# Turn of the row maxima, query products and output products placed per attention layer

### What does this kernel compute?

```python
x = x + L0_attn(layernorm(x))        # 16 heads of 16, rotary q and k, biases
x = x + L0_xattn(layernorm(x), ctx)  # one head, tanh(We [q, k]) against v
x = x + L0_ffn(layernorm(x))         # top-1 routed LoRA experts, 256 -> 1024 -> 256
x = x + L1_attn(layernorm(x))        # 16 heads of 16, no biases
x = x + L1_xattn(layernorm(x), ctx)  # 16 heads of 16, masked
x = x + L1_ffn(layernorm(x))         # ternary weights, exact gelu, layer norm

# the attention in each 16-head layer
scores = q @ k.T / 4
probs = softmax(scores)              # per head, over 128 keys
out = (probs @ v).reshape(128, 256) @ Wout
```

### What does the change do?

Six things move; no operation is added or taken away.

- In the rotary layer `turn_maxima` is issued between the two triples of `scores` and not after them, and `shift_scores` comes directly after the scores, ahead of the transposes (first half) and of the first output products (second half).
- In the rotary layer VectorE takes the fourth maximum of the second half ahead of the scaled query.
- In the rotary layer ScalarE copies the high part of the transposed input after two of the four exponentials and not ahead of them.
- In the plain self layer the first three query products of group G + 2 go ahead of the coarse scores of the group's second sequence.
- In the plain self layer the first of two output projections is split: four products ahead of the shift, two after it.
- In the plain self layer VectorE makes the low part of the transposed input between the two low parts of the masked query, and not after them.

The cross layer keeps its order, and the residual add of `add_output` stays on VectorE.

```diff
@@ -102,11 +102,13 @@
             self.before.sem_ctx.close()
 
 
-def three_pass(pe, out, w_hi, w_lo, m_hi, m_lo, chunks, begins=True, ends=True):
+def three_pass(pe, out, w_hi, w_lo, m_hi, m_lo, chunks, begins=True, ends=True, products=None):
 
     last = None
     for k in range(chunks):
         for n, (w, m) in enumerate(((w_hi, m_hi), (w_lo, m_hi), (w_hi, m_lo))):
+            if products is not None and 3 * k + n not in products:
+                continue
             last = pe.matmul(out, w(k), m(k), start=(begins and k == 0 and n == 0), stop=(ends and k == chunks - 1 and n == 2))
     return last
 
@@ -742,6 +744,10 @@
     def normed_here(w):
 
         return not isinstance(w, int) or (1 if x_dram is None else 0) <= w < N
+
+    def self_ahead(w):
+
+        return not rope and not at(w)[0].cross
 
     def is_first(w):
 
@@ -969,16 +975,17 @@
                         high_k(G + 1, odd)
                 if inside(G):
                     take_rows(G, 0)
-                if normed_here(G + 2):
-                    lay, n = at(G + 2)
-                    lay.norm.act_high(act, n, FA, lay.xT_hi[parity])
-                    if x_dram is not None and is_first(G + 2):
-                        first.wt.prepare_act(act)
-                        first.wt.wait_in(act)
-                        act.wait_ge(constants.ready, 1)
-                if last_of(G):
-                    next_norm.act_high(act, 0, FA)
                 for j in range(NQ):
+                    high_at = NQ // 2 if rope else 0
+                    if j == high_at and normed_here(G + 2):
+                        lay, n = at(G + 2)
+                        lay.norm.act_high(act, n, FA, lay.xT_hi[parity])
+                        if x_dram is not None and is_first(G + 2):
+                            first.wt.prepare_act(act)
+                            first.wt.wait_in(act)
+                            act.wait_ge(constants.ready, 1)
+                    if j == high_at and last_of(G):
+                        next_norm.act_high(act, 0, FA)
                     if inside(G):
                         exp_step(G, 0, j)
                 if at_first(G, -1):
@@ -1233,6 +1240,11 @@
                     for j in range(NQ - 1):
                         max_step(G, b, j)
 
+            def low_x(w, par):
+
+                lay, n = at(w)
+                lay.norm.dve_low(dve, n, FA, lay.xT_hi[par], lay.xT_lo[par])
+
             def first_half(G, parity):
                 odd = 1 - parity
                 if inside(G):
@@ -1259,6 +1271,8 @@
                     else:
                         low_k(G + 1, odd)
                         low_q(G + 1, odd, 0)
+                        if normed_here(G + 2) and self_ahead(G):
+                            low_x(G + 2, parity)
                         low_q(G + 1, odd, 1)
                 if inside(G - 1):
                     invert((G - 1) * PAIR + 1)
@@ -1269,9 +1283,8 @@
                 piece(G, 1)
                 if rope and at_first(G, -1):
                     low_q(G + 1, odd, 1)
-                if normed_here(G + 2) and not (x_dram is None and at_first(G, -1)):
-                    lay, n = at(G + 2)
-                    lay.norm.dve_low(dve, n, FA, lay.xT_hi[parity], lay.xT_lo[parity])
+                if normed_here(G + 2) and not (x_dram is None and at_first(G, -1)) and not (inside(G + 1) and self_ahead(G)):
+                    low_x(G + 2, parity)
                     if x_dram is not None and is_first(G + 2):
                         for i in range(KC):
                             first.wt.dve_piece(dve, i)
@@ -1292,10 +1305,13 @@
 
             def second_half(G, parity):
                 odd = 1 - parity
+                if rope and inside(G):
+                    max_step(G, 1, NQ - 1)
                 if inside(G + 2) and at(G + 2)[0].scaled_q and not at_first(G, -1):
                     scaled_query(G + 2)
+                if not rope and inside(G):
+                    max_step(G, 1, NQ - 1)
                 if inside(G):
-                    max_step(G, 1, NQ - 1)
                     turn_values(G * PAIR)
                 piece(G, 4)
                 if x_dram is None and inside(G + 1) and not at(G + 1)[0].cross:
@@ -1413,6 +1429,8 @@
                 pe.wait_ge(max_ok, step(G, b, NQ - 1))
                 at_least(pe, exp_ok, step(G, b, 0))
                 for i in range(3 * KC):
+                    if rope and i == 3:
+                        turn_maxima(G, b)
                     for j in range(NQ):
                         s2_pass(b, j, par, i // 3, i % 3)
                 if at(G)[0].cross:
@@ -1420,6 +1438,8 @@
                         pe.wait_ge(mask_link, 7 + 2 * QH)
                     for j in range(NQ):
                         add_masks(S2[j], key_masks, j, False)
+                if not rope:
+                    turn_maxima(G, b)
 
             def turn_maxima(G, b):
 
@@ -1451,12 +1471,13 @@
                                          start=True, stop=True)
                     last.then_inc(av_full, 1)
 
-            def project(bank, wt, cols, hi, lo, parts=range(KC)):
+            def project(bank, wt, cols, hi, lo, parts=range(KC), products=None):
 
                 for m in parts:
                     wcol = slice(cols.start + m * P, cols.start + (m + 1) * P)
                     last = three_pass(pe, bank[:, m * TOK:(m + 1) * TOK], lambda k: wt.hi[:, k, wcol],
-                                      lambda k: wt.lo[:, k, wcol], lambda k: hi[:, k, :], lambda k: lo[:, k, :], KC)
+                                      lambda k: wt.lo[:, k, wcol], lambda k: hi[:, k, :], lambda k: lo[:, k, :], KC,
+                                      products=products)
                 return last
 
             def transposes(w):
@@ -1470,13 +1491,19 @@
                 pe.wait_ge(out_free, N - 2)
                 next_norm.pe_transpose(pe, 0, FA)
 
-            def queries(w, par):
+            def queries(w, par, part=None):
 
                 lay, n = at(w)
-                pe.wait_ge(lay.norm.lo_ok, n + 1)
-                if isinstance(n, int) and n == 0:
+                if part != 1:
+                    pe.wait_ge(lay.norm.lo_ok, n + 1)
+                if part != 1 and isinstance(n, int) and n == 0:
                     lay.wt.wait_split(pe, KC)
-                project(FA, lay.wt, WQ, lay.xT_hi[par], lay.xT_lo[par]).then_inc(q_full, 1)
+                x, begun = (lay.xT_hi[par], lay.xT_lo[par]), KC + 1
+                if part != 1:
+                    project(FA, lay.wt, WQ, *x, parts=(0,), products=range(begun))
+                if part != 0:
+                    project(FA, lay.wt, WQ, *x, parts=(0,), products=range(begun, 3 * KC))
+                    project(FA, lay.wt, WQ, *x, parts=(1,)).then_inc(q_full, 1)
 
             def keys(w, par, m):
 
@@ -1515,18 +1542,19 @@
                                          start=(k == 0 and n == 0), stop=(k == KC - 1 and n == 1))
                 last.then_inc(vo_full, 1)
 
-            def output(G, b):
+            def output(G, b, products=range(3 * KC)):
 
                 wt = at(G)[0].wt
-                pe.wait_ge(olo_ok, G * PAIR + b + 1)
-                if b == 0:
+                if products[0] == 0:
+                    pe.wait_ge(olo_ok, G * PAIR + b + 1)
+                if b == 0 and products[0] == 0:
                     pe.wait_ge(q_taken, min(G + 4, N) if isinstance(G, int) else G + 4)
                     if isinstance(G, int) and G + 3 >= N:
                         pe.wait_ge(out_free, G)
                     if last_of(G + 1):
                         pe.wait_ge(next_norm.lo_ok, 1)
                 last = three_pass(pe, FA[:, b * D:(b + 1) * D], lambda k: o_hi[:, b, k, :], lambda k: o_lo[:, b, k, :],
-                                  lambda k: wt.hi[:, k, WO], lambda k: wt.lo[:, k, WO], KC)
+                                  lambda k: wt.hi[:, k, WO], lambda k: wt.lo[:, k, WO], KC, products=products)
                 if b == PAIR - 1:
                     last.then_inc(out_full, 1)
 
@@ -1539,26 +1567,29 @@
                 odd = 1 - parity
                 if inside(G):
                     scores(G, 0, parity)
-                    turn_maxima(G, 0)
                 piece(G, 0)
+                if rope and inside(G):
+                    shift_scores(G, 0)
                 if normed_here(G + 2):
                     transposes(G + 2)
                 if last_of(G):
                     next_transposes()
-                if inside(G):
+                if not rope and inside(G):
                     shift_scores(G, 0)
                 piece(G, 1)
                 if at_first(G, -1):
                     fill(pe, consts, S2[0], 5 if x_dram is not None else 3)
                 if inside(G + 1):
                     values(G + 1, odd)
+                if inside(G) and inside(G + 2) and self_ahead(G):
+                    queries(G + 2, parity, 0)
                 if inside(G):
                     maximum_scores(G, 1)
```

(12 more changed lines are left out.)

### Where does the old version spend its time?

The page is one execution under the profiler, slowest core; times in us unless marked ns, Lnnn a source line. Parts: engine busy times, 40 slices in busy tenths (PEclk is TensorE's granted clock), DMA queues, the critical chain, the costliest instruction groups (busy, mean ns, idle before and its releaser), DMA issues. The chain is left out here.

```text
span 1272.4 us, 41371 instructions
## 1 busy us (share of the span) xinstructions
PE 1205.9 (95%) x15386; PEld 1051.7 (83%) x15386; DVE 1000.9 (79%) x2464; ACT 822.4 (65%) x1719; POOL 405.5 (32%) x606
## 2 busy tenths in 40 slices
PE   8999999899988999999889999999999998899997
PEld 7788887699878999999777888877777775689997
DVE  6999999656665555555599999989999999588885
ACT  4778777355654554455477878867777785366652
POOL 2333332232212122121211222212222222298884
PEclk9999999899997999999999999999999999999999
DMA  7000000031101000000201000000000000000000
GB/s 255 2 3 0 0 1 3 4 129 34 34 9 34 2 0 0 1 1 1 63 2 69 1 0 1 3 18 20 20 17 25 17 11 3 18 18 25 33 26 33
DMA packets 17189, 29.69 MB, mean 23 GB/s; under 512 B 3792, under 2 KB 8016, under 8 KB 16688
## 3 DMA queue, kind: packets, MB, share of 16 engines
q1 hardware_dynamic: 17072, 28.10, 6.8%
HBM read 23.90 MB, written 4.19 MB: 22 GB/s over the span
## 5 line engine op out<-in xcount | busy, mean ns | idle before, releaser
L1126 DVE TENSOR_REDUCE a_row_max<-a_S 128x4 bf16<-128x512 f32 x384 | 241.1, 679 | 30.3 <-PE a_S L1361 16.1
L842 POOL TENSOR_TENSOR all_odd_split<-a_o_cols,all_odd_split 128x256 fp32r<-128x256 f32 x96 | 71.6, 746 | 440.2 <-ACT all_odd_split L893 440.2
L882 ACT ACTIVATE a_probs<-a_S 128x512 f32<-128x512 f32 x384 | 198.1, 608 | 12.8 <-PE a_S L1436 12.7
L192 POOL TENSOR_TENSOR all_var_eps<-all_moments,all_ln_eps 128x2 f32<-128x2 f32 x96 | 25.1, 262 | 315.3 <-DVE all_moments L187 262.7
L888 ACT ACTIVATE a_max_rows<-a_S 128x128 bf16<-128x128 f32 x96 | 26.6, 277 | 131.5 <-PE a_S L1427 131.5
L1449 PE MATMUL a_AV<-a_probs,a_v_pad 128*32 128x128 f32 x3072 | 105.8, 278 | 0.8 <-ACT a_v_pad L941 0.4
L1370 PE MATMUL a_S<-a_qm_hi,all_odd_split 32*128 32x256 f32 x1536 | 94.1, 300 | 12.6 <-DVE a_row_max L1126 8.8
L1370 PEld LDWEIGHTS a_S<-a_qm_hi,all_odd_split 32*128 32x128 f32 x1536 | 69.8, 183 | 34.4 <-issue 18.6
L110 PE MATMUL c_OUT<-all_odd_split,c_h_hi 128*128 128x256 f32 x512 | 94.3, 282 | 0.9 <-DVE all_x_res L2091 0.9
L1449 PEld LDWEIGHTS a_AV<-a_probs,a_v_pad 128*32 128x32 f32 x3072 | 79.0, 111 | 15.3 <-issue 2.3
L2214 POOL TENSOR_TENSOR d_scaled_hid<-d_hid,all_odd_weights 128x512 f32<-128x512 f32 x64 | 81.4, 1291 | 7.5 <-ACT d_hid L2246 6.5
(11 more groups left out here) (308 smaller groups left out, 3735.5 us busy)
## 6 DMA issues: line engine op xcount, KB each, us to landing
all_cx<-in_ctx_turned SPq DMA_DIRECT2D x32, 256.0 KB, 2.7
out_x<-all_x_res SPq DMA_DIRECT2D x16, 256.0 KB, 2.0
all_x_res<-in_x SPq DMA_DIRECT2D x7, 512.0 KB, 8.2
b_routed_wi<-in_L_ffn_wi_W SPq DMA_DIRECT2D x1, 1024.0 KB, 5.3
b_routed_wo<-in_L_ffn_wo_W SPq DMA_DIRECT2D x1, 1024.0 KB, 7.4
all_even_weights<-in_L_ffn_W_fc SPq DMA_DIRECT2D x1, 1024.0 KB, 4.8
all_even_weights<-in_L_ffn_W_proj SPq DMA_DIRECT2D x1, 1024.0 KB, 6.9
a_a_raw<-in_L_attn_Wqkv SPq DMA_DIRECT2D x3, 256.0 KB, 3.5
```

The source lines that it names most:

```text
L842: pool.tensor_tensor(o_lo[:, b], o_cols[b][:], f32(o_hi[:, b]), ALU.subtract).then_inc(olo_ok, 1)
L882: act.activation(probs[:, b * NQ + j, :], S2[j][:], ACT.Exp, scale=DH ** -0.5).then_inc(exp_ok, 1)
L1126: dve.tensor_reduce(row_max[:, j, 0:QH], S1[j][:].rearrange("p (h k) -> p h k", h=QH), AXX, ALU.max).then_inc(max_ok, 1)
```

### What were the times without the change?

| | before |
|---|---|
| time, median of 3 runs | 1268.61 us (1265.56 to 1269.28) |
| the profiled execution | 1274.15 us, span 1272.4 us |
| TensorE busy | 1205.9 us, 95% of the span |
| TensorE weight loads | 1051.7 us, 83% |
| VectorE busy | 1000.9 us, 79% |
| ScalarE busy | 822.4 us, 65% |
| GpSimd busy | 405.5 us, 32% |
| row maxima (VectorE, L1126) | 384 of 679 ns |
| exponentials (ScalarE, L882) | 384 of 608 ns |
| score products (TensorE, L1370) | 94.1 us in all |
| coarse score products (TensorE, L1361) | 67.9 us in all |
| six output products of one sequence, start to start (self layer, 709.15 to 710.02) | 0.87 us |

### What was expected?

TensorE was taken to bound both changed layers, VectorE close behind, so only TensorE's waits could be won: 1268.6 less 5 us (rotary) and 3 us (self), about 1261 us, range 1253 to 1269.

### Faster or slower?

The kernel now needs 0.56% less time.

The kernel after takes 1259.3 us (median of 4 runs, 1258.36 to 1261.5) against 1267.62 us for the kernel before beside it (median of 4, 1265.56 to 1269.28): ratio 0.9944, 95% interval 0.9929 to 0.9959, so 5.2 to 9.0 us less by the interval and 8.3 us by the two medians.

A forecast was written before the change was run, and what follows sets the result against it.

The forecast's parts named there:

- 5 us were forecast for the rotary layer: Rotary layer: net 0.35 us less per group, over 14 groups 5 us; VectorE's 13.10 us leaves at most 0.6 us.
- 3 us for the plain self layer: Plain self layer: moved query and output products hide part of 2 x 0.3 us; net 0.2 us, over 14 groups 3 us.
- the start of the sum, 1268.6 us: Whole kernel: the time before the change, from which the forecast subtracted 5 and 3 us.
- the coarse scores take 0.64 us where 0.30 would do: Both layers: eight maximum-score products wait for exponentials to free their banks; 0.3 us counted, twice a group.
- the earlier shift and the exponentials ahead of the copy remove most of twice 0.3 us: Rotary layer: earlier shift, with exponentials ahead of the normalised input's copy, removes most of 2 x 0.3 us bank waits.
- the fourth maximum first removes 0.2 us: Rotary group, second half: taking the fourth maximum ahead of the query's scaling on VectorE removes 0.2 us before the turn.
- half the scores cover turn, row copy and return too little, and 0.23 us is lost twice: Rotary layer: half the scores, 0.45 us, cover turn, row copy and return, which used 0.68 us; 0.23 us lost twice.
- four output products cover 0.1 us too little: Plain self layer: four output products, 0.58 us, cover 0.1 us less than the 0.68 us used.
- the low part of the input is wanted sooner, at some cost: Plain self layer: the input's low part is wanted sooner, counted against the gain with no size of its own.
- The way to the other side: Rotary layer: TensorE waits 0.5 us each half, group grows 0.4 us, time 1274 us; slower by over 0.3% had chance 0.10.

### Why was the prediction right, and where its steps were not?

The forecast was 1261 us with a range of 1253 to 1269 and faster at 0.66; measured were 1259.3 us and 5.2 to 9.0 us less. The total and its two halves came out: 5 us were forecast for the rotary layer and its moves alone measured 4.6 us (interval 2.2 to 7.1), 3 us for the plain self layer and its moves alone measured 2.9 us (1.1 to 4.7). Several steps below the sum were off, and they cancelled, so that the closeness of the total is in part luck: a steady rotary group gained 0.25 us where 0.35 was forecast, and a steady self group 0.3 us where 0.2 was forecast, but only about seven self groups are steady and not 14. Of the 1.7 us between 1261 and 1259.3 us, 1.0 us lies in the start of the sum, 1268.6 us, where the kernel before took 1267.62 us beside the new one.

**The main cause.** TensorE waited inside its groups for two other engines, and the new order puts its own products into those waits.

In the plain self layer, ScalarE's exponentials held the PSUM banks that the next coarse score products write. These eight products took 0.64 us start to start before and 0.44 us after, twice a group, and a group went from 13.22 to 12.92 us. In the first half three query products now stand ahead of them; in the second half the shift comes 0.22 us sooner, and with it the exponentials. With half of each exponential left out, the order of before also had 0.44 us and groups of 12.91 us, and the order of after 12.92 us: nothing was left for the change to win. In this kernel a coarse product into any column of a bank waits for a semaphore that the exponential on that bank raises at its end; with short exponentials the wait is gone, 0.20 us less at each of the two places. The Trainium skill (PSUM — Partial Sum Buffer, "PSUM bank collisions raise a hardware error") says that PSUM has to be guarded by semaphores by bank and quadrant and not by address. No run here guards by column, so none shows what a finer guard would do.

In the rotary layer, the gain is in the second half of a group: 6.83 us before and 6.45 us after, while the first half went from 6.78 to 6.95 us. It needs the fourth maximum moved on VectorE together with the new places of turn, shift and copy. With the fourth maximum alone put ahead of the scaled query, the kernel took 1266.81 us against 1266.77 us: the turn waited 0.23 us less, and the output products, which write the bank that the scaled query reads, waited 0.23 us more. With the turn between the triples, the early shift and the later copy, but not that move, and the self layer in its old order, the kernel took 1273.87 us against 1266.77 us, since the turn, now wanted in the middle of the scores, stood idle 0.56 us for the maximum. With all of them, the maximum is ready in the middle of the scores, and the second triple of scores and the shift run while VectorE scales the query. The way from the first score product to the coarse scores, over the same products, fell from 4.05 to 3.87 us, and the coarse scores from 0.64 to 0.44 us, as their exponentials start sooner. Those two make the 0.38 us of the second half.

**Point by point.**

- Forecast: the coarse scores take 0.64 us where 0.30 would do. The place was right, the size was not. The 0.30 us was a third of the time of 24 other products; freed of every wait, the eight take 0.44 us in each run. The wait was 0.20 us at each place, not 0.3.
- Forecast for the rotary layer: the earlier shift and the exponentials ahead of the copy remove most of twice 0.3 us (the net 0.35 us counts the whole 0.6). Half of it failed. In the second half it went (0.64 to 0.44 us). In the first half the coarse scores take 0.73 us, more than before: the copy of the normalised input (0.60 us) now lies between the second and the third exponential, and the third bank comes free only after it. The shift did come earlier, but the copy was moved from ahead of the exponentials into their middle, still ahead of the one that counts. With short exponentials this stretch is 0.44 us too.
- Forecast: the fourth maximum first removes 0.2 us. As a term of its own it was wrong. Alone it is worth nothing measurable (ratio 0.9997, interval 0.998 to 1.0014); the forecast didn't follow who else waits for the scaled query that it delays.
- Forecast: half the scores cover turn, row copy and return too little, and 0.23 us is lost twice. Mis-sized. The shift follows the turn after 0.68 to 0.69 us, as it did in the first half before, and the second triple of products fills that time nearly whole. From the first score product to the coarse scores the first half grew from 3.54 to 3.62 us, so the loss is 0.08 us there. The second half takes 3.87 us, 0.11 us over the 3.76 us that the self layer takes for the same products.
- Forecast for the self layer: four output products cover 0.1 us too little. No loss. From the first score product to the coarse scores it is 3.76 us before (0.91 + 0.91 + 1.94) and after (0.91 + 0.69 + 2.16). The products moved behind the shift do there what they did ahead of it, and the exponentials start 0.22 us earlier.
- Forecast for the self layer: the low part of the input is wanted sooner, at some cost. No wait. The query products follow the values without a gap (0.28 us row at 709.21 us, the next at 709.32 us in the trace after).
- The way to the other side, the turn waiting 0.5 us in each half for the maximum and the row copy, and a time of 1274 us, did not happen. A run without the move of the maximum comes near it: 1273.87 us, and a group longer by 0.32 us (13.67 to 13.99) where 0.4 was named. That the totals agree is partly luck, as one wait of 0.56 us stands there, in the second half, and not two. What kept it away was that move, which the forecast had put down as a separate small gain.

**Why the self layer gives 2.9 us and not 4.8.** A gain of 0.3 us in all 16 groups would be 4.8 us, and the self moves alone measured 2.9 us with an interval that just misses this. Two traces at nearly the same clock tell why, one with the self layer in the old order and one in the new: from its first scores to those of the cross layer it takes 223.17 and 221.11 us. The seven steady groups in the middle make 2.1 us of that (92.71 to 90.61 us), the first four and a half 0.7 us more, the next three lose 0.1 us (40.43 to 40.55 us), and the passage to the cross layer loses 0.6 us (25.41 to 26.02 us; in the kernel after it takes 24.87 us, so this part varies). In those next three groups TensorE waits for VectorE: in the kernel after, the turn in the second half comes 1.20 and 1.27 us behind the first score product where it came 1.02 and 1.20 us behind it before, waiting for the row maxima.

What stays open is which of the three moves on TensorE and ScalarE the rotary gain needs, and why the passage to the cross layer varies; in the steady rotary groups the gain is 0.25 us, for 16 groups 4.0 us, within the interval of what its moves measured.

### What carries over to other kernels?

Between engines that are each 95% busy, a move is priced by who waits next: put a reduction ahead of a scaling, and whoever needs the scaling's bank will wait, unless other work is put there at the same time. Try such moves together, since in the rotary layer the move on VectorE alone gave nothing, the three on TensorE and ScalarE without it +0.5%, and all of them -0.4%. And to see whether a short run of matmuls is waiting, compare its start to start with the same run where its supplier has less work, not with another kind of product.

### What did the runs show of the hardware that was not expected?

- A wait inside a run of overlapping matmuls does not show as idle time. The coarse scores of the self layer lost 0.20 us twice a group, yet the rows of TensorE's waits list none for them in the steady groups. It is read from the distance between the starts, or from how long the row of the eight lasts: 0.71 us before against 0.51 us after for the products, and 0.51 against 0.30 us for their weight loads. The Trainium skill (Perfetto Trace Analysis, "Optimization Strategy") advises looking for the gaps between an engine's slices and for the semaphore behind each; in this trace that finds the 0.16 us ahead of the turn, and not the 0.20 us at the coarse scores of the self layer.
- Eight products of 32 rows by 256 columns on four row strips take 0.44 us, 24 of the same shape 0.91 us, with no wait that the traces show in either. By these two, 16 more products take 0.47 us, so that an estimated 0.20 us of the 0.44 does not depend on their number.
- The mean granted clock can differ between two executions in a stage that is the same in both: 0.97 and 0.99 in the routed stage were 3.4 us, 0.94 and 1.00 at the start of the self layer 2.5 us (60.34 and 57.85 us in the same order). That is of the size of either half of this change.
